# One more shared-expert unit ahead of the routed experts, and the token table's matmuls one per step

### Which function is being tuned?

```python
logits = (x @ wt.T + repeat(g @ wg.T)) / 2            # 8 experts
topk_w, topk_idx = top_k(softmax(logits), 2)          # normalised to sum 1
y_all = einsum(leaky(x @ w_gate) * (x @ w_up), w_down)  # per expert
y = sum over the 2 choices of y_all[chosen] * topk_w
p = leaky(x @ sw_gate) * (x @ sw_up) @ sw_down        # shared expert, all tokens
z = y + p
# then: pooled = z.mean(1); 2 of 8 dense experts per batch; gelu; gated sum
out = x + sum over e of gates[e] * gelu(z @ expert_w[e].T + expert_b[e])
```

### What does the change do?

SH_G goes from 11 to 12. So units 0 to 11 lie ahead of the routed tiles, unit 12 is worked at their end, and 13 to 15 behind (before: 0 to 10, 11, and 12 to 15). GpSimd takes the products of unit 10, which VectorE had, and VectorE those of unit 11. The eight groups of table matmuls start one step later (step 25 instead of 24) and stand one behind each step (25 to 32), where before two steps had two groups. ScalarE's exponential at step FILL_AT moves by one step with it.

```diff
-        SH_X, SH_T, SH_G = 4, 10, 11
-        TIE_AT, FILL_AT = NU + 3, NU + 8
-        FILLS = {FILL_AT: (0,), FILL_AT + 1: (1,), FILL_AT + 2: (2,), FILL_AT + 3: (3, 4), FILL_AT + 4: (5, 6), FILL_AT + 5: (7,)}
+        SH_X, SH_T, SH_G = 4, 10, 12
+        TIE_AT, FILL_AT = NU + 3, NU + 9
...
-                for m in FILLS.get(v, ()):
-                    fill_table2(m)
+                if FILL_AT <= v < FILL_AT + NT2:
+                    fill_table2(v - FILL_AT)
```

### What did one profiled run look like?

The page is one execution under the profiler, slowest core; times in us unless marked ns, Lnnn a source line. Parts: engine busy times, 40 slices in busy tenths (PEclk is TensorE's granted clock), DMA queues, the critical chain, the costliest instruction groups (busy, mean ns, idle before and its releaser), DMA issues.

```text
span 596.7 us, 11286 instructions
## 1 busy us (share of the span) xinstructions
PE 539.6 (90%) x3716; PEld 458.0 (77%) x3716; DVE 319.9 (54%) x968; ACT 237.2 (40%) x663; POOL 235.7 (39%) x319
## 2 busy tenths in 40 slices
PE   2899998941899999999999999999999998998885
PEld 2788886721799999998878978888888786776664
DVE  2767758577122224752537954444444354666564
ACT  1465445520111111115544245555555454443432
POOL 1412211041211121004825465555555078777860
PEclk9999999875799999999999999999999999999998
DMA  6980000185996531522378025665555324655552
GB/s 127 345 345 2 1 2 1 63 361 215 279 311 229 181 113 47 152 89 63 89 238 268 1 64 154 161 161 160 158 158 150 93 72 124 186 172 173 168 168 74
DMA packets 53205, 88.28 MB, mean 148 GB/s; under 512 B 11250, under 2 KB 43891, under 8 KB 51604
## 3 DMA queue, kind: packets, MB, share of 16 engines
q1 hardware_dynamic: 45028, 65.29, 31.7%
q0 software_dynamic: 8112, 22.16, 15.4%
HBM read 62.38 MB, written 25.04 MB: 146 GB/s over the span
## 4 chain that ended last, share of the span: by engine, by line
PE 71%; POOL 13%; issue 6%; DVE 5%; DMA 3%; ACT 2%; SPq 1%; DVEq 0%; POOLq 0%; ACTq 0%
POOL arena L910 11%; PE psum L1285 10%; PE psum L1524 10%; PE psum L1296 9%; PE psum L1443 7%; PE psum L1156 6%; PE psum L1538 5%; PE psum L1128 5%; PE psum L1453 3%; PE psum L1516 3%; POOL iota_i L939 2%; PE psum L1136 2%; PE psum L1471 1%; PE psum L1532 1%; PE psum L1150 1%
## 5 line engine op out<-in xcount | busy, mean ns | idle before, releaser
L910 POOL DMA_INDIRECT arena<-x,row_tok x71 | 68.3, 962 | 53.5 <-PE psum L1516 44.4
L910 POOL DMA_INDIRECT arena<-y_sorted,pos_k_i x64 | 65.3, 1021 | 35.8 <-DMA y_sorted<-arena 15.6
L1524 PE MATMUL psum<-big_w,arena 128*128 x284 | 72.9, 379 | 0.0
L1820 ACT ACTIVATE arena<-psum,arena 128x128 f32<-128x128 f32 x64 | 18.3, 368 | 118.2 <-PE psum L1285 88.0
L1285 PEld LDWEIGHTS psum<-arena,big_w 128*128 128x128 f32 x512 | 61.6, 197 | 2.8 <-issue 1.2
L1285 PE MATMUL psum<-arena,big_w 128*128 128x128 f32 x512 | 62.0, 281 | 1.5 <-DVE arena L2506 1.5
L1590 PE MATMUL psum<-big_w,arena 128*128 x256 | 63.3, 380 | 0.0
L1443 PE MATMUL psum<-arena,big_w 128*128 128x256 f32 x256 | 59.9, 381 | 0.2 <-ACT arena L1839 0.2
L1524 PEld LDWEIGHTS psum<-big_w,arena 128*128 128x128 f32 x284 | 53.7, 190 | 7.2
L1296 PE MATMUL psum<-arena 128*128 128x256 f32 (+1 forms) x256 | 57.7, 379 | 0.0
L2742 DVE SCALAR_TENSOR_TENSOR arena<-arena 128x128 f32<-128x128 f32 x71 | 20.8, 293 | 60.8 <-ACT arena L1906 60.4
(11 more groups left out here) (322 smaller groups left out, 961.3 us busy)
## 6 DMA issues: line engine op xcount, KB each, us to landing
y_sorted<-arena SPq DMA_DIRECT2D x71, 128.0 KB
big_w<-w SPq DMA_DIRECT2D x8, 1024.0 KB, 4.7
tokens<-x SPq DMA_DIRECT2D x4, 1024.0 KB, 14.9
x<-tokens SPq DMA_DIRECT2D x16, 256.0 KB, 2.8
z_kept<-arena SPq DMA_DIRECT2D x16, 256.0 KB
out<-arena SPq DMA_DIRECT2D x16, 256.0 KB
y_late<-arena SPq DMA_DIRECT2D x16, 128.0 KB, 1.7
big_w<-expert_w_t SPq DMA_DIRECT2D x1, 2048.0 KB, 7.5
```

What stands on the lines that cost most here:

```text
L910: pool.indirect_dma_start(dst, None, rows, bass.IndirectOffsetOnAxis(ap=idx, axis=0)).then_inc(done, 16)
L1524: mm = pe.matmul(bank[2 + i % RT][:, 0:2 * M1], c_gt[i % RT][:, k, :], mgu_s[:, k, bass.ds(e, 1), :].rearrange("p a m -> p (a m)"), start= ...
```

### What were the times without the change?

| what | value |
|---|---|
| time, median of 3 | 597.03 us (596.93 to 598.48) |
| profiled execution | 598.48 us, its span in the trace 596.7 us |
| TensorE busy | 539.6 us (90%) |
| VectorE busy | 319.9 us (54%) |
| ScalarE busy | 237.2 us (40%) |
| GpSimd busy | 235.7 us (39%) |
| chain that ended last | PE 71%, POOL 13%, issue 6%, DVE 5%, DMA 3%, ACT 2% |
| 64 gathers from y_sorted (line 910, POOL) | 65.3 us busy, 1021 ns mean |
| up projections (line 1443, PE) | 256 records, 59.9 us |
| down projections (line 1453, PE) | 128 records, 30.6 us |

### What did the forecast say?

TensorE was taken to bound the stretch ahead of the expert tiles, and GpSimd's 64 gathers the end. The sum was 597.03 + 5.2 - 0.3 = 601.9 us, range 600.4 to 603.2 us.

### Faster or slower?

Run time went up by 1.0%.

The kernel after took 602.81 us (median of 4, 602.26 to 604.72) beside 596.98 us (596.69 to 598.48) for the kernel before: a ratio of 1.010 with a 95% interval of 1.0072 to 1.013, or +5.83 us (4.3 to 7.8 by the interval). Single executions spread more widely: all 19 on record of the kernel after lie between 601.05 and 606.85 us (median 602.80), and 32 more of the kernel before, made with the experiments, between 596.63 and 602.3 us. The profiled execution took 606.32 us, with a span of 604.6 us, against 598.48 and 596.7 us before; it lies above the median, so its stages are compared by their lengths. (Where a kernel has a line removed, the numbers behind it are one or two lower: 1442 for 1443, 909 for 910.)

A forecast was written before the change was run, and what follows sets the result against it.

The forecast's parts named there:

- The cost ahead: Ahead of the routed tiles, where TensorE has no room: one more unit brings table and all 71 expert tiles 5.2 us later.
- Spreading the table's matmuls is free: Table groups one step later and spread: costs nothing by itself; TensorE's sum is the same and the vector engine keeps ahead.
- Nothing is given back: Behind the expert tiles: the removed 5.2 us of matmuls lie beside GpSimd's gather chain, so TensorE would only wait there.
- The credit of 0.3 us: The 64 gathers behind the tiles: a little less disturbance of them was credited with 0.3 us off the time.
- The strongest way out: The 64 gathers: all at 1.44 us instead of 1.53 us average would bring back 6 us, giving 596.2 us.

### Why the forecast of a slower kernel held

**The main cause.** One unit of the shared expert, two up projections and a down projection of 1.73 us each on TensorE, was moved from a stage whose end GpSimd's gathers set to one in which TensorE has no idle time. Ahead of the routed tiles TensorE was busy 21.00 of 21 us, and the profile after has the table row_tok 5.19 us later against the last common instruction (26.57 instead of 21.38 us), with the first tile as much later. Behind the tiles the end is set by GpSimd's 64 gathers. Taking 5.2 us of TensorE work out of that stage alone gave a ratio of 0.9995 (0.9974 to 1.0017): it is worth nothing there, so the moved unit is a pure addition. Measured +5.83 us.

**The cost ahead, forecast as 5.2 us: right.** It was the price of three projections added in front of the table's last group, with the two behind it still two. With the unit moved but the table's matmuls left in their old places the table came on time (21.40 us), the first tile still came 4.91 us late, and the time rose by a ratio of 1.0128 (1.0101 to 1.0154). TensorE had no idle time between pos_k_i and the first tile there either (29.80 us busy of 29.80). So it is the unit's place in TensorE's order and not the late table. From the other side: halving the up projections of three units ahead of the table in the changed kernel brought the table 3.59 us forward and the time down from 1.010 (1.0072 to 1.013) to 1.004 (1.0009 to 1.0071) of the kernel before, about 3.6 us and by the intervals somewhere from 1 to 6.

**Spreading the table's matmuls is free: right as placed, and not in general.** With the added unit there are two projections behind the last group, which cover the 3.54 us from the table to the first tile, as before. Spread without the unit, nothing was left behind the last group; TensorE stood idle for 3.61 us at the first tile, its granted clock was 0.54 in the 2.5 us behind that wait, and the kernel took 1.0034 (1.0016 to 1.0052) times as long.

**Nothing is given back: right at the end, not on the way.** It was said that TensorE would only wait in the place from which the unit was taken, as the first sum needs four gathers. In the profile after it waits there for 2.16 us, ahead of line 1568 (the first transpose of the summed rows). The rest was a head start: before, TensorE reached that transpose 12.46 us behind the first gather without waiting, after it started 9.19 us behind. Up to the sixth of the 16 batches the dense part stays about 3.2 us ahead (41.39 us behind the first gather instead of 44.63), by the ninth the lead is down to 0.27 us and the last batch starts at 104.75 us instead of 103.98, since its gathers set it. With TensorE's work behind the tiles cut by 5.2 us and nothing moved, the lead came and went in the same way (9.11 us at the first batch, 60.54 instead of 60.69 at the ninth).

**The credit of 0.3 us for gathers less disturbed: not seen.** The stretch from first to last gather was 98.99 us after and 98.19 us before; with 5.2 us less work on TensorE beside them it was 97.80 us. Over the six kernels that keep the memsets it lay between 97.80 and 98.99 us, so a term of 0.3 us has nothing in the runs to rest on. Without it the sum is 602.2 us, beside 602.81 us measured. The strongest way out, in which all gathers go at their best step of 1.44 us, did not happen. It was also counted too small: 576.86 us is where the last gather starts and not its landing (that ends at 580.10 us), so the 98.19 us are 63 steps of 1.56 us and the way out was worth 7.5 us and not 6. After, the step was (585.17 - 486.18) / 63 = 1.57 us. The profile shows why little could be expected: slow gathers coincide with VectorE's work in the dense stage, which the change does not touch. In the timeline after:

```profile
525.16 1.47 POOL L909 DMA_INDIRECT arena<-y_sorted,pos_k_i  x1 [0.52 <-issue]
525.72 1.79 DVE L2758 SCALAR_TENSOR_TENSOR arena<-arena,w_k 128x256 f32<-128x256 f32 x4
```

This gather, the longest of the 64, took 1.47 us where the usual one takes 0.95. In the same trace the 27 gathers that overlap one of these sums took 1.09 us in the mean, and the 16 beside which VectorE ran nothing 0.96. The Trainium skill, "SBUF — State Buffer", section "Who interferes with whom", says that a VectorE instruction with two SBUF inputs contends with a GpSimd instruction that reads SBUF; it also has a probe in which such an instruction did not stall a DMA. The sums have two SBUF inputs, and the trace has the gathers beside them longer, but other VectorE instructions often run beside them too and no run measured the pair by itself: the cause is not shown.

**What is not shown.** That the unit would be repaid if TensorE set the last stage was tried by taking the memsets from between the gathers in both kernels. Both got slower (1.0283 and 1.0316 of the kernel before) instead of coming under TensorE's limit, so this stays an argument. Nor is it shown why the total grew by 5.83 us and not 5.2; the interval of 4.3 to 7.8 us holds both.

### What carries over to other kernels?

Before moving work between two stages, read in each which engine the chain of waits runs on; TensorE was 90% busy over the whole span and yet 5.2 us of work added to it cost 5.19 us in one stage, and 5.2 us taken away were worth nothing 130 us later. An engine that runs without a gap in the first microseconds of a stage need not set the stage's end: here TensorE lost its head start to the gathers within nine batches. Work of an in-order engine that stands ahead of a hand-over delays it whether it sits before or after the piece that the next engine needs; only the last few instructions, which cover the latency of the first gather, are free. And when a stage is relieved, look for the next limit close below: here VectorE took over after 3.6 of 5.2 us.

### What did the runs show of the hardware that was not expected?

- GpSimd's row gathers start closer together without a memset between them (1.25 us apart instead of 1.44) and the kernel is 15 us slower with them (614.66 beside 599.67 us): running ahead to the limit of its buffers, GpSimd then waited 26.0 us in six waits for VectorE, behind waits of ScalarE of up to 6.8 us whose releaser the profile doesn't know. That this is what made the kernel slower was not tested.
- A gather of 128 rows of 1 KB needs 3.04 us from its issue to the first matmul on its rows (352.70 to 355.74 us; 3.07 us where TensorE stood idle for it), and 3.24 us to landing for the last one at 585.17 us. The Trainium skill, "DMA: Bandwidth & Descriptors", section "Anatomy of one DMA — SWDGE (gpsimd) path", gives about 2.0 us plus the bytes at 436 GB/s; by that an estimate for 128 KB is 2.3 us. The measured number is 0.7 to 0.9 us above it.
- A wait of TensorE can cost more than its length. In the profile after it waited 3.22 us for a sum at 555.20 us; between 558 and 562 us the granted clock was 0.50, the lower of its two levels (1.2 GHz), and eight matmul records of line 1589 took 3.62 us instead of the 1.89 us of the other batches. The gathers set the end there, so whether the total holds any of it isn't shown.
- The unchanged kernel took 596.7 to 602.3 us in 25 executions on one chip, about as wide as the effect studied; the profiled executions place 3.4 us of such differences ahead of the changed part.
